# Two attention-times-values calls side by side, and g made ahead of the half FFN

**Profile.** One profiled execution on the slowest core, in us unless ns is written; L12 is line 12 of the kernel. 1 busy time (PEld: TensorE's weight loads), 2 busy tenths in 40 slices (PEclk: granted clock), 3 DMA queues, 4 the chain that ended last, 5 costly groups with the idle time before them and its releaser, 6 DMA issues.

```text
span 1797.5 us, 32753 instructions
## 1 busy us (share of the span) xinstructions
PE 1680.3 (93%) x9512; PEld 1089.5 (61%) x9512; DVE 1258.9 (70%) x2422; ACT 1122.2 (62%) x2122; POOL 1397.4 (78%) x903
## 2 busy tenths in 40 slices
PE   5777999999999999999999989999999999999986
PEld 4334666666666666666666656666666666666655
DVE  4655777777777777777777757777777777777643
ACT  0345667666666766666676656666666666666643
POOL 0247988888888888888988868988888888888882
PEclk9889999999999999999999999999999999999998
DMA  4554455445545544554455444455445545544200
GB/s 107 95 103 99 87 111 113 86 94 114 108 99 105 119 86 96 111 107 101 98 119 93 97 93 106 97 114 108 90 95 111 111 98 106 119 86 95 65 24 24
DMA packets 117123, 174.93 MB, mean 97 GB/s; under 512 B 18240, under 2 KB 54720, under 8 KB 116928
## 3 DMA queue, kind: packets, MB, share of 16 engines
q1 hardware_dynamic: 116928, 172.62, 46.7%
HBM read 53.02 MB, written 16.78 MB: 39 GB/s over the span
## 4 chain that ended last, share of the span: by engine, by line
PE 84%; DVE 5%; ACT 4%; issue 3%; POOL 3%; DMA 1%; SPq 0%; ACTq 0%; POOLq 0%; DVEq 0%
PE ps_f L698 18%; PE ps_pv L638 14%; PE ps_st L623 13%; PE ps_s L602 12%; PE ps_f L712 10%; PE ps_m L649 3%; PE ps_m L669 3%; DVE gt_lo L997 3%; ACT gt_hi L797 2%; PE ps_m L680 2%; PE ps_m L569 2%; PE ps_m L659 1%; PE ps_m L589 1%; ACT tanh_g L858 1%; POOL hid_lo L449 1%
## 5 line engine op out<-in xcount | busy, mean ns | idle before, releaser
L1005 DVE TENSOR_REDUCE row_neg<-ps_s 128x1 f32<-128x512 f32 x1024 | 694.4, 683 | 305.2 <-PE ps_s L602 297.9
L824 ACT ACTIVATE probs<-ps_st 128x512 f32<-128x512 f32 x1024 | 601.6, 600 | 305.4 <-PE ps_st L623 304.6
L419 POOL TENSOR_TENSOR tile_sum<-tile_sum,probs 128x1024 f32<-128x1024 f32 x256 | 608.2, 2392 | 4.0 <-ACT probs L824 4.0
L623 PE MATMUL ps_st<-g_stack,k_stack 100*128 100x512 f32 x1024 | 452.1, 442 | 4.7 <-issue 4.4
L602 PE MATMUL ps_s<-k_stack,g_stack 98*128 98x512 f32 x1024 | 415.5, 406 | 29.6 <-issue 14.1
L698 PE MATMUL ps_f<-x_t,gu_hi 128*128 128x512 f32 x1536 | 424.9, 399 | 5.7 <-DVE tanh_g L1052 3.1
L415 POOL TENSOR_TENSOR tile_sum<-probs 128x1024 f32<-128x1024 f32 x128 | 304.1, 2397 | 104.8 <-ACT probs L824 72.7
L698 PEld LDWEIGHTS ps_f<-x_t,gu_hi 128*128 128x128 f32 x1536 | 288.3, 190 | 82.5 <-DVE tanh_g L1052 6.3
L623 PEld LDWEIGHTS ps_st<-g_stack,k_stack 100*128 100x128 f32 x1024 | 195.3, 191 | 194.9 <-issue 138.0
L638 PE MATMUL ps_pv<-probs,x_v 128*32 128x512 f32 x2048 | 276.4, 612 | 0.0
L449 POOL TENSOR_TENSOR hid_lo<-hid,hid_hi 128x512 fp32r<-128x512 f32 x192 | 247.0, 1287 | 16.9 <-ACT hid_hi L865 15.1
(11 more groups left out here) (113 smaller groups left out, 1623.6 us busy)
## 6 DMA issues: line engine op xcount, KB each, us to landing
k_stack<-xt SPq DMA_DIRECT2D x256, 128.0 KB, 2.5
g_stack<-gt_hi SPq DMA_DIRECT2D x128, 256.0 KB
x_a<-in_L_attn_x SPq DMA_DIRECT2D x32, 512.0 KB, 7.7
k_stack<-xt SPq DMA_DIRECT2D x256, 64.0 KB, 2.1
g_stack<-gt_lo SPq DMA_DIRECT2D x64, 256.0 KB
x_v<-in_L_attn_x SPq DMA_DIRECT2D x64, 256.0 KB, 6.1
x_r<-in_L_attn_x SPq DMA_DIRECT2D x32, 512.0 KB, 6.7
out_x<-x SPq DMA_DIRECT2D x32, 512.0 KB, 2.7
```

Source lines behind the costliest of these rows:

```text
L419: nc.gpsimd.tensor_tensor(total, total, probs[:, here % RING, heads, :], ALU.add).then_inc(add_done, 1)
L623: mm(ps_st[:, j % 2, :], k_stack[0:ROWS, slot, k * P:(k + 1) * P], g_stack[0:ROWS, slot, :], start=True, stop=True).then_inc(st_ready, 1)
L824: nc.scalar.activation(probs[:, here % RING, j, :], ps_st[:, j % 2, :], ACT.Exp).then_inc(exp_done, 1)
L1005: v.tensor_reduce(row_neg[:, g, j, q:q + 1], ps_s[:, q % 2, :], AX.X, ALU.max, negate=True).then_inc(max_done, 1)
```

**Timings so far.**

| | before |
|---|---|
| median of 3 runs | 1800.73 us (1800.39 to 1803.66) |
| the profiled execution: time | 1799.3 us |
| its span | 1797.5 us |
| mean granted TensorE clock | 0.983 |
| TensorE busy | 1680.3 us, 93% |
| GpSimd busy | 1397.4 us, 78% |
| VectorE busy | 1258.9 us, 70% |
| ScalarE busy | 1122.2 us, 62% |
| share of TensorE in the chain that ended last | 84% |

**Task.**

```python
# x: (32, 512, 256); H = 8 heads of DH = 32; HIDDEN = 768
q, k, v = lowrank(xh, Uq, Vq, bq), lowrank(xh, Uk, Vk, bk), lowrank(xh, Uv, Vv, bv)
attn = softmax(einsum('bqhd,bkhd->bhqk', q, k) / DH ** 0.5)
x = layernorm(x + einsum('bhqk,bkhd->bqhd', attn, v).reshape(b, s, D))
h = silu(x @ wg.T) * (x @ wu.T)
x = layernorm(x + h @ wd.T)
```

**Patch.** In TensorE's order `values` moves to the start of even blocks and to the end of odd blocks, so that the calls of an odd block and of the even block after it follow one another; `prob_sums` (blocks 1 and 5) moves in front of the odd call, and `make_g` in front of the first FFN half. ScalarE's and VectorE's orders follow: `copy_attention` comes first in blocks 0 and 4, `high_g` before `tanhs`, `copy_sums` after the fourth exp, `low_g` before `hidden`.

```diff
--- before.py
+++ after.py
@@ -718,13 +718,15 @@
 
             def blocks(s, general):
                 for i in range(BLOCKS):
+                    if i % 2 == 0:
+                        values(s, i)
                     key_scores(s, i, 0)
                     scores(s, i, 0)
                     if i % 4 == 3:
                         transpose_max(s, i)
-                    half_ffn(s, i, 0, general)
                     if i % 4 == 1:
                         make_g(s, i)
+                    half_ffn(s, i, 0, general)
                     key_scores(s, i, 1)
                     scores(s, i, 1)
                     if i % 4 == 0:
@@ -735,9 +737,6 @@
                     scores(s, i, 2)
                     if i % 4 == 1:
                         make_c(s, i)
-                    values(s, i)
-                    if i % 4 == 1:
-                        prob_sums(s, i)
                     if i == 7:
                         transpose_x1(s, i, 0)
                     if i == 0:
@@ -747,6 +746,10 @@
                     half_ffn(s, i, 1, general)
                     if i % 4 == 3:
                         project(s, i)
+                    if i % 4 == 1:
+                        prob_sums(s, i)
+                    if i % 2 == 1:
+                        values(s, i)
                     number = s.c * BLOCKS + i
                     if s.trip is None and 1 <= number <= PREP_BANKS:
                         transpose_weights(number - 1)
@@ -866,12 +869,14 @@
 
             def blocks(s):
                 for i in range(BLOCKS):
+                    if i % 4 == 0:
+                        copy_attention(s, i)
                     exps(s, i, 0)
                     if i % 4 == 3:
                         high_neg(s, i)
-                    tanhs(s, i)
                     if i % 4 == 1:
                         high_g(s, i)
+                    tanhs(s, i)
                     exps(s, i, 1)
                     if i == 6 and (b := at(s, i, LAG_NORM)):
                         apply_norm(b, 0, range(2), x1_done)
@@ -883,14 +888,13 @@
                     exps(s, i, 2)
                     if i % 4 == 1:
                         copy_c(s, i)
-                        copy_sums(s, i)
                     if i == 7:
                         high_x1(s, i, 0)
                     if i == 0:
                         high_x1(s, i, 1)
-                    if i % 4 == 0:
-                        copy_attention(s, i)
                     exps(s, i, 3)
+                    if i % 4 == 1:
+                        copy_sums(s, i)
                     if i == 6 and (b := at(s, i, LAG_NORM)):
                         apply_norm(b, 0, range(2, T), x1_done)
                     if i == 2 and (b := at(s, i, LAG_NORM2)):
@@ -1075,10 +1079,10 @@
                         low_neg(s, i)
                     if i % 4 == 0:
                         scale_rows(s, i - 1)
+                    if i % 4 == 1:
+                        low_g(s, i)
                     hidden(s, i)
                     output(s, i)
-                    if i % 4 == 1:
-                        low_g(s, i)
                     maxima(s, i, 1)
                     gate(s, i)
                     if i % 4 == 0:
```

**Forecast.** TensorE was taken to set the pace; 2.2 us won against 3.1 us lost left 0.9 us a batch lost over 32 batches, halved or less to 8 us in all: 1808 us, range 1775 to 1830.

**Effect.** Change in run time: +5.3%.

The changed kernel takes 1896.12 us (median of 4 runs, 1894.41 to 1899.02) against 1800.56 us before: the ratio is 1.0528, with a 95% interval of 1.0509 to 1.0548. That is 95.6 us more, where about 8 more had been forecast.

The account below looks back on a forecast made before the run.

Parts of the forecast that it names:

- The stop ahead of make_c: TensorE's 0.62 us stop for `gt_lo`, twice a batch, covered by moving `make_g` ahead of four FFN matmuls: 1.2 us a batch won.
- The switches saved: Pairs and `project` ahead of them save six values-call switches, separate `transpose_x1` calls return two; 0.25 us each, 1.0 us won.
- ScalarE in blocks 2 and 3: Two values calls leave this stretch, 2.3 us of cover; ScalarE is nearly always busy, so about 1.1 us becomes a wait.
- The wait on hid_lo in block 7: Second FFN half, bound by GpSimd's chain from block 5's `mean_var`; one values call leaves, about 1.8 us of new wait.
- transpose_x1 was priced as a switch: The separate `transpose_x1` calls were charged only as giving back two of six saved switches, at 0.25 us each.
- The small waits on maxima: Small waits on maxima were to add 0.2 us a batch to the loss.
- waits of one batch partly cover one another: Ground for halving or more the net loss of 0.9 us a batch, to 8 us in all.

**Why the prediction was wrong.**

The prediction said 1808 us, 1775 to 1830, from a sum of 2.2 us won and 3.1 us lost in a batch, and 8 us in all. The kernel took 1896.1 us. The direction was right, from a sum that hardly leaned that way, and the size was not.

**The main cause of the loss.** TensorE's order holds stretches whose length other engines set: one matmul starts a chain over ScalarE, VectorE or GpSimd, and a later matmul waits for its end. In the kernel before the values calls stood in these stretches and cost nothing there. The change takes them out; the stretches keep their length, and the calls, at the edges of the blocks, cost about 0.93 us each in full. In block 7 it takes 2.98 us (median) from the second `key_scores` to the second FFN half with the call, 2.94 us without it, and 2.99 us once it is back. In block 0 it takes 2.01 us from `transpose_x` to `transpose_x1` with the call, 2.01 us without it, and 2.01 us once it is back. With these two calls put back, and ScalarE's copy for block 0 with them, the kernel took 1839.0 us, so they are 57 of the 95.6 us. With those of blocks 2, 3 and 6 back as well, where the calls had covered waits for ScalarE's exps, it took 1817.8 us, 21 us less again. With only `make_g` and its two casts moved ahead, and no values call moved at all, it took 1783.7 us: everything the change does besides costs 112 us. 34 us of these are not split further.

**The stop ahead of make_c, 1.2 us a batch won: right and under-sized here.** The prediction moved `make_g` ahead of four FFN matmuls to cover 0.62 us of idle time twice a batch. In the changed kernel the step from the score matmul to `make_c` goes from 1.02 to 0.24 us, twice a batch, 1.56 us. With that move alone only 16.4 us of the launch are won, since in block 5 `prob_sums` then waits for the same bank (18.4 us in 29 waits); the change's late sums cover that.

**The switches saved, 1.0 us a batch: about right.** A switch is the extra time on entering or leaving a values call. A pair takes 1.83 to 1.86 us instead of 2.00 and saves an entry of 0.09 and an exit of 0.10: 0.35 us each, 1.4 us for four. `project`, which takes 0.98 us where a values call follows and took 0.81 us in front of `key_scores`, gives some 0.2 back.

**ScalarE in blocks 2 and 3, 1.1 us lost: right.** The prediction said that exps would come too late once the calls no longer stood in front of them. The last FFN half of block 2 to the next `key_scores` went from 0.93 to 1.41 us, and in block 3 the steps into and out of the fourth `key_scores` went from 0.24 to 0.69 us and from 0.34 to 0.54 us: 1.1 us. The same happens from block 6 to block 7, which the prediction left out: 0.93 to 1.41 us, and then 0.24 to 0.68 us (median; 0.54 to 1.50), part of it for `c_rows`. That is 0.9 us a batch.

**The wait on hid_lo in block 7, 1.8 us lost: right in place, wrong in cause, too large.** It is 1.1 us (0.24 to 1.32 us between two starts, from the last score matmul of the block to the second FFN half). The prediction took GpSimd's queue since `mean_var` of block 5 as the bound, as GpSimd ran without a gap there before. For the kernel before that reading holds by 0.1 us in the batch that it was read from: `hid_lo` started 0.19 us after the cast that it needs, where GpSimd starts 0.08 us after it when it waits for nothing else. In the changed kernel GpSimd stands idle for 1.29 us in the batch looked at (median 0.74) and waits for the cast on ScalarE, which stands behind the exp of TensorE's own `key_scores` 1 of that block. Four steps, exp, `hid_hi`, `hid_lo`, matmul, make the 2.9 us. With this one call put back ahead of `transpose_x1` the kernel took 1874.5 us, and TensorE's idle time for `hid_lo` fell from 31.1 to 3.4 us. The Trainium skill, Perfetto Trace Analysis, section on the per-instruction lifecycle, says that semaphore waits and propagation lie outside the profiled window; the trace agrees with a gap of 0.06 to 0.08 us at each of the last two hand-overs of this chain.

**The step that failed first: transpose_x1 was priced as a switch and not as a wait.** The prediction said that the separate `transpose_x1` calls give back two switches. In block 0 the call that stood ahead of it covered the 2.0 us for which ps_m is taken by `transpose_x`; without it TensorE waits for `xt`, and 1.1 us a batch is lost (0.24 to 1.33 us between two starts), about 34 us in 31 batches. The sum had nothing for it. That call and its ScalarE copy put back alone gave 1873.8 us, 22 us less: the stretch stays as long as it was, and what is saved is the call's time outside it, 0.85 us a batch (a pair's 1.85 us against 1.00 us for the call that is left).

**The small waits on maxima, 0.2 us: too small.** These are stops of a score matmul until VectorE has taken a maximum out of its bank. In blocks 1 and 5 the fourth `key_scores` to its score matmul takes 0.58 and 0.59 us, where a step without a wait takes 0.24 us: 0.7 us a batch.

**A second step that failed: "waits of one batch partly cover one another".** The prediction had a net loss of 0.9 us a batch, 29 us in 32 batches, and cut it to 8 us on that ground, which is 21 us of the miss. The waits did not cover one another: the calls of blocks 0 and 7 put back one at a time gave 22 us each and left the other's wait at 31.1 us and 27.4 us, unchanged. The stretches lie one behind the other in TensorE's order, so their waits add.

**The sum as measured.** Won are about 2.8 us a batch (1.56 and 1.2). Found as waits are 1.1 (exps in blocks 2 and 3), 0.9 (block 6 to 7), 1.1 (`hid_lo`), 1.1 (`xt`) and 0.7 (maxima), 4.9 us. The measured 3.35 us a batch call for some 6.1 us lost; of the 1.2 us that remain, 0.4 are at the start of block 5 (0.24 to 0.52 us and then 0.24 to 0.34 us), and the rest is in small pieces. The largest errors of the prediction's sum are thus terms that it did not have: 1.1 us for `xt`, 0.9 us for block 6 to 7, and these small stops. Against them stand 0.7 us that it charged too much for `hid_lo` and 0.6 us that it credited too little. The batch, too, was taken as 49.4 us and is 52 us, which moved nothing in the sum.

**What stays open.** The kernel in which no two calls touch (1817.8 us) is 34 us slower than the one in which only `make_g` and its casts moved (1783.7 us). Most of that is a stop for `c_rows` at the start of block 7, about 0.8 us a batch by the steps there. The stop ends a chain that begins with `transpose_x` of block 4 and runs over twelve transfers that SyncE issues one after the other, about 0.65 us apart. The values call of block 4 stood behind `transpose_x` in TensorE's order and now stands ahead of it, so TensorE comes to the end of this chain sooner; that this is the cause was argued from the trace and not tried. In block 0, too, no run split the call from ScalarE's copy.

**What to carry to other kernels.**

Work that an engine does while it waits for others is free, and the same work anywhere else costs its full length. Before moving a block of work, ask of each place it leaves: from which of this engine's instructions does the next wait's chain start, and is the distance held by that chain? If the start is the engine's own earlier instruction, the distance did not shrink here (2.0 and 2.9 us with the call and without), and such waits in different stretches add up. A saving on switches of 0.3 us is then small beside the cover that a call of 1 us gives; move what has no stretch to fill, as the move of `make_g` showed (16 us won), and look which user of the shared bank comes next.

**What was not expected of the hardware.**

What a group of plain float32 matmuls takes depends on what follows it: eight small `project` matmuls take 0.98 us where a values call follows and 0.81 us where a float32r score matmul does, while the sums go the other way, 0.88 us ahead of a values call and 1.00 us ahead of a score matmul. And one batch of each trace takes 59.8 us (before) or 62.0 us (after) where its neighbours take 52 and 55.3 us. It is the batch in which TensorE's loop of twelve batches turns. The trace of before shows two stops there, of 2.44 and 2.19 us, in which the engine waited for nothing that the profile names; right behind them, from 1054 to 1060 us of the span, the granted clock is 0.50, the lower of its two levels (1.2 GHz of 2.4), and the FFN matmuls start 0.21 us apart instead of 0.12. In the changed kernel the stops are 1.60 and 2.20 us, and the FFN matmuls behind them start 0.21 us apart as well (granted clock 0.50 from 1113 to 1116 us). That the turn of the loop is the cause was not tried; both kernels have it once, for 7.8 and 6.7 us more than a usual batch, so it makes at most about 1 us of the difference.
